# Routing weight carried with the scattered rows, gathers that add in place, and quantisation moved one tile back

**Profiler page.** One profiled execution on the slowest core, in us unless ns is written; L12 is line 12 of the kernel. 1 busy time (PEld: TensorE's weight loads), 2 busy tenths in 40 slices (PEclk: granted clock), 3 DMA queues, 4 the chain that ended last, 5 costly groups with the idle time before them and its releaser, 6 DMA issues. The chain is left out here.

```text
span 1118.3 us, 15391 instructions
## 1 busy us (share of the span) xinstructions
PE 799.5 (71%) x3948; PEld 610.0 (55%) x3949; DVE 917.1 (82%) x971; ACT 525.4 (47%) x858; POOL 452.7 (40%) x352
## 2 busy tenths in 40 slices
PE   1018859778999589949849769889834667678765
PEld 1017637557676477849749658778722333333332
DVE  6999994986831189989989979999926999999885
ACT  3335533323211344543534525454314888888884
POOL 3863313413257442453271554464044444552210
PEclk9999879889999899978969869999956799998998
DMA  3327662320034835544553555564157344431111
GB/s 119 99 78 240 231 216 76 132 85 1 20 123 170 281 118 173 192 130 165 185 157 134 176 169 166 169 211 157 39 191 185 74 97 103 104 91 42 38 38 38
DMA packets 66217, 145.81 MB, mean 130 GB/s; under 512 B 7731, under 2 KB 7731, under 8 KB 65907
## 3 DMA queue, kind: packets, MB, share of 16 engines
q1 hardware_dynamic: 56438, 120.02, 32.2%
q0 software_dynamic: 9728, 25.17, 8.8%
HBM read 103.75 MB, written 41.42 MB: 130 GB/s over the span
## 5 line engine op out<-in xcount | busy, mean ns | idle before, releaser
L1081 PE MATMUL ps<-wuh,ah 128*128 x376 | 138.1, 367 | 68.6 <-POOL wul L844 65.0
L844 POOL TENSOR_TENSOR wul<-rawu,wuh 128x704 f32 (+1 forms) x64 | 117.1, 1859 | 124.0 <-ACT wuh L887 124.0
L1081 PE MATMUL ps<-wul,ah 128*128 x376 | 131.2, 349 | 0.0
L1081 PE MATMUL ps<-wuh,al 128*128 x376 | 131.0, 348 | 0.0
L1081 PEld LDWEIGHTS ps<-wuh,ah 128*128 128x128 f32 x376 | 79.5, 211 | 78.8 <-issue 78.6
L848 POOL TENSOR_TENSOR wdl<-rawd,wdh 128x512 f32 (+3 forms) x48 | 68.5, 1454 | 95.1 <-ACT wdh L895 95.1
L1411 PE MATMUL ps_i<-wq,xqT 128*128 128x512 bf16 x256 | 76.1, 464 | 35.8 <-DVE pre L1358 34.7
L917 ACT ACTIVATE gatev<-ps 128x352 f32<-128x352 f32 x47 | 21.6, 460 | 130.5 <-DVE piece L1008 59.3
L1081 PEld LDWEIGHTS ps<-wul,ah 128*128 128x128 f32 x376 | 79.6, 212 | 0.1
L648 PE MATMUL ps_u<-xh,s13h 128*128 128x512 f32 (+1 forms) x192 | 79.6, 415 | 0.0
L1081 PEld LDWEIGHTS ps<-wuh,al 128*128 128x128 f32 x376 | 79.4, 211 | 0.0
(11 more groups left out here) (214 smaller groups left out, 2400.6 us busy)
## 6 DMA issues: line engine op xcount, KB each, us to landing
rawu<-w SPq DMA_DIRECT2D x64, 352.0 KB, 4.1
rows_in<-xslots SPq DMA_DIRECT2D x47, 256.0 KB, 3.5
yslots<-y_sb SPq DMA_DIRECT2D x47, 256.0 KB, 2.4
xslots<-zero SPq DMA_DIRECT2D x9, 1280.0 KB, 6.9
k_in<-kT SPq DMA_DIRECT2D x32, 256.0 KB, 3.0
raw<-wp SPq DMA_DIRECT2D x16, 512.0 KB, 4.7
rawd<-w SPq DMA_DIRECT2D x32, 256.0 KB, 4.4
piece<-wp SPq DMA_DIRECT2D x16, 512.0 KB, 5.2
```

Of the source, the lines that this page charges most:

```text
L844: pool.tensor_tensor(buffer(wul, n, j), rawu[:, j], f32(buffer(wuh, n, j)), ALU.subtract).then_inc(s["pool_lo"], 1)
L1081: last = pe.matmul(ps[:, p, 0:F], l_[:, p, c], r_, start=(c == 0 and k == 0), stop=(c == CK - 1 and k == 2))
```

**Starting point.**

- median of three runs: 1123.96 us
- profiled execution, its own time: 1120.05 us
- its span: 1118.3 us
- mean granted TensorE clock: 0.893
- busy: TensorE / VectorE / ScalarE / GpSimd: 799.5 / 917.1 / 525.4 / 452.7 us
- last stage, 830 to 1118 us: TensorE / VectorE / ScalarE / GpSimd busy: 187.19 / 238.90 / 211.21 / 105.73 us
- last stage, mean granted clock: 0.86
- `pre` (L1358), 16 times: 2.28 us each, starting from 866.5 to 1092.7 us
- bias rows of `up` (L1415), four matmuls: 1.28 us
- `ps_k` transposes (L1422), eight of them: 0.62 us

**Task.**

```python
# layer 0
m = bi_wkv(x, side, side, w0, u0, cond)            # scans over time, per channel
scores = softmax(m @ gate_w.T); weights, indices = top_k(scores, 2)      # 16 experts
y = 0
for e in range(16):
    w_e = sum(where(indices == e, weights, 0), axis=-1)
    y = y + ((silu(m @ w1[e].T) * (m @ w3[e].T)) @ w2[e].T) * w_e[:, None]
z = (silu(m @ sw1.T) * (m @ sw3.T)) @ sw2.T        # shared expert
x = x + y + z
# layer 1
m = bi_wkv(x, side, side, w1, u1, cond)            # = sigmoid(x) * ratio(side)
h = gelu(silu(bitlinear158(m, W1, b1)))            # 512 -> 2048, x quantised per token
h = layer_norm(h, ln_g, ln_b)
x = x + bitlinear158(h, W2, b2)                    # 2048 -> 512, h quantised per token
```

**Modification.**

1. Scattered rows get one more element (513 instead of 512), which holds half the routing weight; the rows go to a new DRAM tensor. The scatters are ordered by choice first (all 16 tiles for k = 0, then k = 1), and the column is rewritten in between, after the first scatters of a half have landed.
2. In the experts the product that had a constant 0.5 takes that column instead. The row load is issued two blocks ahead rather than three, and waits for the hidden product.
3. GpSimd adds x into the shared result in DRAM, in four transfers spread over the expert stage.
4. In the last stage the gathers add straight into the residual tile, the second after the first has landed, and VectorE's two `combine` operations and the `x` transfers go. The shared rows come in five larger loads, and the bias `b1` is loaded ahead of `lng` and `lnb`.
5. Three small ScalarE operations and one of VectorE (`beta`) per tile move to GpSimd.
6. VectorE's last four operations of a step (largest value of `hid`, two small ones, `hq`) become `quantise`, which is run for tile t - 1 directly after `pre` of tile t. `mix` moves behind the centring operation. TensorE's and ScalarE's order is as before, but for what was removed.

```diff
@@ scatter (GpSimd) @@
-                        t, k = n // TOPK, n % TOPK
+                        k, t = n // NT, n % NT
+                        h = t // HALF
+                        if k and t % HALF == 0:
+                            pool.wait_ge(s[f"scattered{h}"], 16 * HALF)
+                            pool.tensor_scalar(tok[:, t:t + HALF, C], weight[:, 1, t:t + HALF], HIDDEN, None,
+                                               ALU.mult).then_inc(s["column"], 1)
+                            pool.wait_ge(s["column"], 2 + h)
                         pool.indirect_dma_start(
-                            xslots, bass.IndirectOffsetOnAxis(ap=slot[:, k, t:t + 1], axis=0),
-                            tok[:, t], None).then_inc(s["scattered"], 16)
+                            xrows, bass.IndirectOffsetOnAxis(ap=slot[:, k, t:t + 1], axis=0),
+                            tok[:, t], None).then_inc(s[f"scattered{h}"], 16)
@@ experts @@
-                        sp.wait_ge(s["x_turned"], i - NROWS + 1)
-                    sp.dma_start(rows_in[:, q], xslots[ds(i * P, P)]).then_inc(s[f"rows_in{q}"], 16)
+                        sp.wait_ge(s["hidden"], i - NROWS + 1)
+                    sp.dma_start(rows_in[:, q], xrows[ds(i * P, P)]).then_inc(s[f"rows_in{q}"], 16)
...
+                def add_x(b):
+                    wait(pool, s["x_added"], 16 * b)
+                    pool.dma_start(yshared[TT * b:TT * (b + 1)].rearrange("t p c -> p t c"),
+                                   x[TT * b:TT * (b + 1)].rearrange("t p c -> p t c"), accum_op=ALU.add).then_inc(s["x_added"], 16)
...
+                at_block = [1, 9, 17, 25, 33, NBLK]
+                for b in range(B + 1):
+                    with pool.Fori(at_block[b], at_block[b + 1]) as i:
+                        when_fresh(pool, i, turn, split)
+                    if b < B:
+                        add_x(b)
...
-                    dve.scalar_tensor_tensor(out=hid[:, 0:F], in0=gatev[:], scalar=0.5, in1=ps_3[:, p, 0:F],
+                    dve.scalar_tensor_tensor(out=hid[:, 0:F], in0=gatev[:], scalar=rows_in[:, q, C:ROW], in1=ps_3[:, p, 0:F],
@@ last stage, transfers @@
-                    for k, dst in enumerate((ya, yb)):
-                        pool.indirect_dma_start(dst[:, p], None, yslots, bass.IndirectOffsetOnAxis(
-                            ap=slot[:, k, t:t + 1], axis=0)).then_inc(s[f"gathered{p}"], 16)
-                    pool.wait_ge(s[f"base_in{p}"], 16 * nth(t))
-                    pool.dma_start(x1[:, t], x[t], accum_op=ALU.add).then_inc(s[f"gathered{p}"], 16)
+                    if k:
+                        pool.wait_ge(s[f"gathered0{t % 2}"], 16 * (t // 2 + 1))
+                    wait(pool, s[f"gathered{k}{t % 2}"], 16 * (t // 2))
+                    pool.indirect_dma_start(x1[:, t], None, yslots, bass.IndirectOffsetOnAxis(
+                        ap=slot[:, k, t:t + 1], axis=0), compute_op=ALU.add).then_inc(s[f"gathered{k}{t % 2}"], 16)
@@ last stage, VectorE @@
-                def combine(t):
-                    p = t % RING
-                    dve.wait_ge(s[f"gathered{p}"], 48 * nth(t))
-                    for k, rows_ in enumerate((ya, yb)):
-                        wait(dve, s["summed"], 2 * t + k)
-                        dve.scalar_tensor_tensor(out=x1[:, t], in0=rows_[:, p], scalar=weight[:, k, t:t + 1], in1=x1[:, t],
-                                                 op0=ALU.mult, op1=ALU.add).then_inc(s["summed"], 1)
+                def quantise(t):
+                    dve.wait_ge(s["normed"], t + 1)
+                    dve.tensor_reduce(col(amax2, t), hid5[:, t % 2], AX_X, ALU.max, apply_absolute_value=True).then_inc(s["tail"], 1)
+                    dve.wait_ge(s["tail"], 3 * t + 1)
+                    dve.tensor_scalar(col(m2, t), col(amax2, t), 1.0 / 127.0, TINY / 127.0, ALU.mult, ALU.max).then_inc(s["tail"], 1)
+                    dve.wait_ge(s["tail"], 3 * t + 2)
+                    dve.reciprocal(col(quant2, t), col(m2, t)).then_inc(s["tail"], 1)
+                    dve.wait_ge(s["tail"], 3 * t + 3)
+                    wait(dve, s["h_turned"], 2 * t)
+                    dve.tensor_scalar(hq[:], hid5[:, t % 2], col(quant2, t), ROUND16, ALU.mult, ALU.add).then_inc(s["hq"], 1)
...
                         dve.scalar_tensor_tensor(out=pre[:], in0=hid5[:, p], scalar=1.0, in1=ps_i[:],
                                                  op0=ALU.add, op1=ALU.mult).then_inc(s["silu2"], 1)
-                    if there(t + LEAD - 1):
-                        mix(t + LEAD - 1)
+                    if there(t - 1):
+                        quantise(t - 1)
...
-                    if there(t + LEAD):
-                        combine(t + LEAD)
...
+                    if there(t + LEAD - 1):
+                        mix(t + LEAD - 1)
```

More of the change, by code:

```diff
@@ L28 @@
 SLOTS = NBLK * P
+ROW = C + 1
 PIECE = 1024
@@ L34 @@
 ROUND16 = 1536.0
+HIDDEN = 0.5
 TINY = 1e-5 * EPS ** 0.5
@@ L100, in build @@
         Ch = region(2 * SFT * T * 4)
-        D = region(NT * C * 4)
+        D = region(NT * ROW * 4)
         W = region(40960)
@@ L109, in build @@
         y_sb = at("y_sb", [P, 2, C], F32, Y)
+        xrows = nc.dram_tensor("xrows", (SLOTS, ROW), F32, kind="Internal").ap()
         def wait(eng, sem, value):
@@ L269, in wkv @@
             return load, load_k, prep_dve, prep_act, prep_pool, mix_dve
-        tok = at("tok", [P, NT, C], F32, D)
+        tok = at("tok", [P, NT, ROW], F32, D)
         with ExitStack() as st:
@@ L291, in build @@
             (hh, hl), _ = place(Ch, [("hh", [P, SFT, T], F32R), ("hl", [P, SFT, T], F32R)])
-            stage = at("stage", [P, 4, SF], F32, D + 8 * C * 4)
-            zero = at("zero", [P, C], F32, D + (NT - 1) * C * 4)
+            stage = at("stage", [P, 4, SF], F32, D + 8 * ROW * 4)
+            zero = at("zero", [P, ROW], F32, D + (NT - 2) * ROW * 4 + 8)
             CLEAR = 5
-            raw = at("raw", [P, 2, PIECE], F32, D + 2 * TT * C * 4)
-            junk2 = at("junk2", [P, PIECE], BF16, D + 3 * TT * C * 4)
+            HALF = NT // 2
+            raw = at("raw", [P, 2, PIECE], F32, D + 2 * TT * ROW * 4)
+            junk2 = at("junk2", [P, PIECE], BF16, D + 3 * TT * ROW * 4 + 16)
             tables, tend = place(W, [
@@ L433, in _ @@
                             pool.wait_ge(s["slots"], 1)
+                            pool.wait_ge(s["column"], 1)
                             scatter(0, 8)
@@ L439, in _ @@
                 scatter(3 * (SFT - 2) + 8, NT * TOPK)
-                pool.wait_ge(s["scattered"], 16 * NT * TOPK)
+                for h in range(2):
+                    pool.wait_ge(s[f"scattered{h}"], 16 * HALF * TOPK)
             @block.scalar
@@ L575, in place_rows @@
                     dve.tensor_copy(slot[:], slotf[:]).then_inc(s["slots"], 1)
+                    dve.wait_ge(s["tok_ready"], NUNIT)
+                    dve.tensor_scalar(tok[:, :, C], weight[:, 0], HIDDEN, None, ALU.mult).then_inc(s["column"], 1)
                     step(dve.tensor_tensor(past[:], ends[0:1].unsqueeze(1).to_broadcast([1, NBLK + 1, E]),
@@ L815, in body @@
                     ahead = not (type(i) is int and i >= NBLK - 2)
-                    if not (type(i) is int and i >= NBLK - NROWS):
-                        rows_load(i + NROWS, part, False)
+                    if ahead:
+                        rows_load(i + 2, (part + 2) % NROWS, is_first(i))
                     if not (type(i) is int and i < 3):
@@ L824, in body @@
                         when_fresh(sp, i + 2, turn_before, weights)
-                for q in range(NROWS):
+                for q in range(2):
                     rows_load(q, q, True)
@@ L848, in split @@
                         pool.tensor_tensor(buffer(wdl, n, j)[0:r], rawd[0:r, j], f32(buffer(wdh, n, j)[0:r]), ALU.subtract).then_inc(s["pool_lo"], 1)
+                def add_x(b):
+                    wait(pool, s["x_added"], 16 * b)
+                    pool.dma_start(yshared[TT * b:TT * (b + 1)].rearrange("t p c -> p t c"),
+                                   x[TT * b:TT * (b + 1)].rearrange("t p c -> p t c"), accum_op=ALU.add).then_inc(s["x_added"], 16)
                 split(0, 0)
-                with pool.Fori(1, NBLK) as i:
-                    when_fresh(pool, i, turn, split)
+                for p in range(2):
+                    pool.wait_ge(shared_out[p], 16 * NT // 2)
+                at_block = [1, 9, 17, 25, 33, NBLK]
[4 more added lines that the diff above has]
+                        add_x(b)
+                pool.wait_ge(s["x_added"], 16 * B)
             @block.scalar
@@ L1037, in body @@
                     early(u, pu, part)
-                    hidden(i, p)
+                    hidden(i, p, part)
                     if not is_first(i):
@@ L1130, in build @@
             assert end <= Bx
-            (lnb_sb, ya, yb, z1, brow, hqT, junk, sig), end = place(Ch, [
```

(69 more changed lines are left out.)

32 lines of the change are left out of this document (7 added, 25 removed).

**Effect.** The edit cost 7.4% of the run time.

The changed kernel took 1203.08 us (median of four runs, 1200.01 to 1208.94), the kernel before 1125.07 us on the same occasions. The ratio is 1.0738, with a 95% interval of 1.0695 to 1.078: 78 us slower, outside the forecast range.

What follows compares the result with a forecast made beforehand. VectorE was taken to bound the last stage before, a ring through four engines after. Terms: 1124 + 22 (ring) - 8 (start of the stage) + 1 (rewritten column) = 1139, taken as 1138 us; range 1116 to 1153 us.

Steps and rivals of the forecast that it cites:

- the start of the last stage: Start of the last stage: bias load ahead of two broadcast loads, four combinations fewer before the first `up`; -8 us.
- The weight in the row, the longer rows and x added in DRAM: Experts: weight column, longer rows and x addition lie beside a bound TensorE; only +1 us counted, for the rewritten column.
- The ring through four engines: Last stage: `pre`, quantising, transposes, `up`, ScalarE and tanh close a ring; 16.6 us per tile, +22 us over 15 intervals.
- the half transpose: Ring term in the last stage: half a transpose of `hq` on TensorE ahead of `up`, 0.5 us.
- the product: Ring term on TensorE: `up` with its bias rows, about 4.4 us at the higher clock or 6.4 at the lower.
- The strongest way to the other side: Last stage: TensorE keeps the higher clock in every `up`, ring about 15.3 us, shorter start wins; 1117 us, chance of faster 0.2.
- the later `mix`: Last stage: ScalarE work delayed by the later `mix` lengthens the ring from 15.3 to about 15.8 us.
- the faster tile: Last stage: ring of a tile whose `up` runs at the higher clock, about 15.8 us; half of the tiles.
- the slower: Last stage: ring of a tile whose `up` runs at the lower clock, 17.3 us; half of the tiles.
- The 13.5 us of VectorE work per tile: Last stage: VectorE's own work falls to about 13.5 us per tile without the combination (1.5 us) and `beta`.
- The rewritten weight column: Weight column rewritten between the scatters, counted as +1 us.

**Why the prediction was wrong.**

The direction was right and one of the three causes was named, but the time was predicted as 1138 us and came out as 1203 us. Two terms of the sum failed: the start of the last stage, for which a gain was predicted (-8 us) and a loss measured (+22.4 us), and the experts, which were put at nothing and lost 24.4 us. By the spans of the stages these two make 55 us of a miss of 70; the rest lies ahead of the experts and in the size of the pace.

- **The start of the last stage (predicted -8 us, measured +22.4 us): a failed step, the largest.** The prediction took the transfer of the bias for the end of the wait, and counted four VectorE operations saved. That the bias arrives sooner was right, 9.2 us instead of 15.1 us into the stage until it is used. It was not the end of the wait any more. The gathers now add in place, each second one waits on GpSimd until the first has landed, and small operations stand behind them: `rstd` of the first two tiles stands behind eleven gathers, its operands were ready at 885.1 us and it ran at 907.0. The prediction gave these waits no duration; GpSimd waited 29.8 us for landings before the first `pre`. Moving `rstd` ahead of one step of gathers took 6.8 us off the start in the profile, with no gain in the time that can be told from the spread (1200.1 us). Holding the 1 MB loads back left the start at 65.1 us. The other 15 us or so are read from the timeline as the chain of landings, and no run has taken that chain away; how much of it is the landing and how much the traffic of the large loads stays open.
- **The weight in the row, the longer rows and x added in DRAM, said to lie beside a bound TensorE in the experts (nothing predicted for the stage, measured +24.4 us): the other failed step.** The weight in the row keeps the row buffer in use until the product behind the up projection, and the row loads were issued two blocks ahead instead of three. The prediction looked at what the longer rows and the addition in DRAM cost and not at when a load is issued. Row loads share SyncE's order with weight loads that block for up to 17.5 us at a change of expert; one block more of lead had covered that. TensorE waited 94.7 us for rows, in part in place of 65.0 us of waits for split weights. With the rows loaded three ahead again (and a constant in place of the weight, so that the kernel leaves the routing weight out) the stage took 452.2 us and the time was 1183.9 us. The longer rows and the addition of x stayed in that run, and the stage was 1.7 us longer than before the change.
- **The ring through four engines (predicted +22 us, measured +27.5 us): right, and the largest single part of the loss.** The prediction said that with `hq` of tile t - 1 computed only behind `pre` of tile t, TensorE's next large product can no longer start behind `pre`. The interval between tiles rose from 15.08 to 16.92 us. With VectorE's old order put back alone it fell to 14.62 us and the time to 1171.4 us; with only this order put into the kernel before, the interval was 16.84 us and the time 1148.0 us against 1120.6 us. Of the terms, in the period looked at, the half transpose was taken as 0.5 us and took 1.03; the product was taken as 4.4 or 6.4 us, half of the tiles each, and took 5.85 with its bias rows. TensorE stands idle for about 5 us in front of the transposes in nearly every tile, and the mean granted clock of the stretch fell from 0.91 to 0.84. The strongest way to the other side, that a TensorE which waits longer would keep the higher level in every product, was wrong. The working also has slips of its own. The 0.5 us for the later `mix` is in the faster tile (15.8 us) and not in the slower (17.3); in both it gives a mean of 16.8 us, nearer to the 16.92. That the two durations of the product alternated was read from two rows and held only up to 976 us. The 13.5 us of VectorE work per tile are the interval less 1.5 us; its busy time fell from 13.9 to 12.4 us. And a ring of 15.3 us is 3 us longer over 15 tiles than the old pace, so that the other way's sum is 1120 and not 1117 us.
- **The rewritten weight column and all else ahead of the experts (predicted +1 us, measured +9.5 us).** The column itself costs 0.3 us twice, and as much again in the waits beside it. The larger part is 5.3 us ahead of the slot numbers; its cause was not tried.

The main cause of the outcome is thus new waits: a chain of engines that quantising one tile behind closes (27.5 us, shown from both sides), row loads issued late behind blocked weight loads (24.4 us, of which the old lead and release with a constant factor took away 22.7), and small operations behind gathers that wait for each other (22.4 us, of which a run took away 6.8). With the first two put back and the third eased the kernel took 1140.3 us, 63 us less, still without the routing weight.

What the change was meant to bring is there. With VectorE's old order it needs 14.6 us per tile and not 15.08, that is 7 us for the stage. It is small against the 1.5 us of combination removed per tile in part because VectorE waits more: in that run 0.8 us per tile for `rstd` from GpSimd (9.5 us in 12 tiles), where before the change it was 0.2 us (2.1 us in 11).

**What to carry to other kernels.**

Moving a stage one step behind on one engine loosens that engine only. Follow the moved result through the fixed orders of its readers, and add up the ring; here TensorE read the moved result ahead of its largest product. A value that travels with a buffer prolongs the buffer's use, and the price is the lead of the load, which has to cover the longest block in the issuing queue and not the time of one load. Before small operations go to the engine that issues gathers, look at what it waits for ahead of them.

**What the runs showed of the hardware that was not expected.**

One of GpSimd's smallest operations became nearly ten times as long by standing beside certain VectorE operations. The mean square to `msv`, one element per partition, took 1,981 ns on average over 15 tiles in the kernel after, and 230 ns with VectorE's order put back. The timeline of the kernel after:

```profile
1114.05 1.39 POOL L1255 TENSOR_SCALAR beta<-m,r,wscale 128x1 f32<-128x1 f32 x1 [2.08 <-DVE m L1379]
1114.10 1.29 DVE L1384 TENSOR_SCALAR hq<-hid,quant 128x2048 f16<-128x2048 f32 x1
...
1115.97 2.34 DVE L1414 SCALAR_TENSOR_TENSOR pre<-hid,negmu,lng_sb 128x2048 f32<-128x2048 f32 x1
1116.06 2.30 POOL L1259 TENSOR_SCALAR msv<-vsum 128x1 f32<-128x1 f32 x1 [0.62 <-ACT junk L1314]
```

and the same two operations with the order put back:

```profile
1040.84 0.34 POOL L1255 TENSOR_SCALAR beta<-m,r,wscale 128x1 f32<-128x1 f32 x1
...
1047.26 0.23 POOL L1259 TENSOR_SCALAR msv<-vsum 128x1 f32<-128x1 f32 x1 [6.09 <-ACT junk L1314]
```

In the kernel after both end within 0.1 us of the VectorE operation beside them (1115.44 and 1115.39, 1118.36 and 1118.31). The Trainium skill, page "Perfetto Trace Analysis", section "Optimizing Scalar/DVE Operations", says that GpSimd and VectorE share a port to SBUF, which certain VectorE operations hold as an exclusive lock, so that moving work from one to the other might not help. The trace agrees: 1.39 and 2.30 us against 0.34 and 0.23 us with the order put back. Here it cost little, since these operations were not on the chain: VectorE waited 2.4 us for the `rstd` behind them in all 15 tiles.

A gather that adds in place landed in 5.0 us in the median from 850 to 925 us. Before, gathers without the addition landed in 5.2 and 4.8 us from 820 to 870 us, beside other loads, so that no slower landing with the addition can be seen here. Their issue on GpSimd took 1.54 us instead of 0.95 to 1.06. What the timeline shows as the cost is that they now go one behind the other.
